# An attention and expert kernel: the setup around the first scores is put in another order

### What is the reference?

```python
xt = jnp.transpose(x, (0, 2, 1))                      # 8, 256, 128
q = xt @ Wq.T                                         # queries = keys = values
qh = q.reshape(B, T, NH, dk).transpose(0, 2, 1, 3)    # 8 heads of 16
scores = scale * jnp.einsum('bhqd,bhkd->bhqk', qh, qh)
logits = (scores * cmask + (1.0 - cmask) * NEG) * rmask
attn = jax.nn.softmax(logits, axis=-1)
ctx = jnp.einsum('bhqk,bhkd->bhqd', attn, qh)
out = ctx @ Wo.T                                      # transposed back
...
# 1024 tokens of 256: gate (32 experts, top 6), scattered to rows per expert,
# silu(x w1) * (x w3) @ w2 per expert, summed with weights, plus the shared pair
x = x + moe(out) + shared(out)
```

### What does the change do?

Four things move. On DVE, two memsets go to the very start; the mask's inverse, its sum and x_sums(0) go ahead of operands(0); and low_sums(0) goes from the end of step 1 to step 2. On PE and ACT, the turning and keeping of the gate and output weights and of the mask, and the first batch's values, go from ahead of step 0 to behind its shift and its exponent, and the first sums of masked values go from step 0 to step 1. ACT issues the loads of x and mask for batches 1 to 7 after its copy of the turned weights and not before it, and SyncE's load of the last constants goes behind that of the condition. On POOL, XI of batch 0 goes ahead of the wait for the token numbers.

```diff
--- before.py
+++ after.py
@@ -283,10 +283,10 @@
 
             sp.dma_start(WQ[:], wq).then_inc(s_wq, 16)
             sp.dma_start(C[:, 0:P], cst[:, 0:P]).then_inc(s_wq, 16)
-            sp.dma_start(C[:, C_IOTA:NCONST], cst[:, C_IOTA:NCONST]).then_inc(s_split, 16)
             sp.wait_ge(s_zero, 1)
             for n in range(2):
                 sp.dma_start(COND[32 * n:32 * n + NB, :], cond).then_inc(s_cond, 16)
+            sp.dma_start(C[:, C_IOTA:NCONST], cst[:, C_IOTA:NCONST]).then_inc(s_split, 16)
             sp.dma_start(CI[:], csti).then_inc(s_tok, 16)
             sp.dma_start(WO[:], wo).then_inc(s_wload, 16)
             sp.dma_start(GW[:], gate_w).then_inc(s_wload, 16)
@@ -319,11 +319,11 @@
             nc.gpsimd.memset(ONES[:].bitcast(F32), 1.0).then_inc(s_blank, 1)
             nc.gpsimd.memset(FILL[:], 0.0).then_inc(s_pool, 1)
             nc.gpsimd.memset(BEFORE[:].bitcast(F32), 0.0)
+            po.wait_ge(s_xm0, 1)
+            nc.gpsimd.tensor_tensor(XI[:, 0, :], X[:, 0, :], XM[:, 0, :], ALU.subtract).then_inc(s_xi, 1)
             po.wait_ge(s_tok, 16)
             po.wait_ge(s_pool, 1)
             nc.gpsimd.tensor_copy(FILL[:, :, ROW - 1], CI[:, NB:NB + 2].bitcast(F32)).then_inc(s_pre, 1)
-            po.wait_ge(s_xm0, 1)
-            nc.gpsimd.tensor_tensor(XI[:, 0, :], X[:, 0, :], XM[:, 0, :], ALU.subtract).then_inc(s_xi, 1)
 
             def mask_x(b):
 
@@ -566,7 +566,11 @@
                 for n in range(1, NB):
                     if project_step(n) == (b, j):
                         project(n, 1)
-                if b == 0 and j in (0, 3):
+                if b == 0 and j == 0:
+                    turn_setup()
+                    project_v(0)
+                if b == 0 and j in (1, 3):
+                    pe.wait_ge(s_vs, 1)
                     pe.wait_ge(s_xs, 1 + j // 2)
                     nc.tensor.matmul(ps[0:HL, B_FIN, 0:P], XS[:], WQT[:], start=True, stop=True).then_inc(s_svp, 1)
                 if j == 0 and b >= 1:
@@ -606,8 +610,6 @@
             stay_awake(B_PO, 4)
             score(0, 0)
             stay_awake(B_NM, 1, P)
-            turn_setup()
-            project_v(0)
             for b in range(NB):
                 for j in range(4):
                     step(b, j)
@@ -676,11 +678,11 @@
         def _(act):
             act.dma_start(X[:, 0, :], x[0]).then_inc(s_first, 16)
             act.dma_start(MASKB[:, 0, :], cond[0:1, :].broadcast_to([P, T])).then_inc(s_first, 16)
+            act.wait_ge(s_tset, 1)
+            nc.scalar.activation(WQT[:], ps[:, B_PJ, 0:P], ACT.Copy).then_inc(s_wqr, 1)
             act.dma_start(X[:, 1:NB, :], x[1:NB].rearrange("b p t -> p b t")).then_inc(s_x0, 16)
             act.dma_start(MASKB[:, 1:NB, :].rearrange("p b t -> p (b t)"),
                           cond.rearrange("(a b) t -> a (b t)", a=1)[:, T:NB * T].broadcast_to([P, (NB - 1) * T])).then_inc(s_mask, 16)
-            act.wait_ge(s_tset, 1)
-            nc.scalar.activation(WQT[:], ps[:, B_PJ, 0:P], ACT.Copy).then_inc(s_wqr, 1)
 
             def keep_setup():
 
@@ -773,10 +775,13 @@
 
             def step(b, j):
                 negmax(b, j)
-                if b == 0 and j in (0, 3):
+                if b == 0 and j in (1, 3):
                     double_sums(j // 2)
                 exps(b, j)
-                if b == 0 and j in (0, 3):
+                if b == 0 and j == 0:
+                    keep_setup()
+                    values(0)
+                if b == 0 and j in (1, 3):
                     masked_sums(j // 2)
                 for n in range(1, NB):
                     if project_step(n) == (b, j):
@@ -800,8 +805,6 @@
                     keep_y(b - 1)
 
             high(0)
-            keep_setup()
-            values(0)
             for b in range(NB):
                 for j in range(4):
                     step(b, j)
@@ -867,6 +870,8 @@
                 ins.then_inc(s_dve, 1)
                 dve.wait_ge(s_dve, order[0])
 
+            link(nc.vector.memset(SV[:].bitcast(F32), 0.0))
+            link(nc.vector.memset(XS[:], 0.0))
             dve.wait_ge(s_first, 32)
             nc.vector.tensor_tensor(XM[:, 0, :], X[:, 0, :], MASKB[:, 0, :], ALU.mult).then_inc(s_xm0, 1)
             dve.wait_ge(s_wq, 32)
@@ -981,26 +986,24 @@
                     context(b - 1, b >= 2)
                 if j == 3 and 2 <= b < NB - 1:
                     choose(b - 2)
+                if b == 0 and j == 2:
+                    low_sums(0)
                 low_negmax(b, j)
                 if (b, j) == (NB - 1, 3):
                     place(b - 2)
                     slots(b - 2)
-                if b == 0 and j == 1:
-                    low_sums(0)
                 if b == 0 and j == 2:
                     x_sums(1)
                 if b == 1 and j == 0:
                     low_sums(1)
 
-            operands(0)
             dve.wait_ge(s_cond, 32)
             link(nc.vector.tensor_scalar(INVC[:], COND[:], -1.0, 1.0, ALU.mult, ALU.add))
-            link(nc.vector.memset(SV[:].bitcast(F32), 0.0))
-            link(nc.vector.memset(XS[:], 0.0))
             link(nc.vector.tensor_reduce(MASKED[:], INVC[0:NB, :], AX.X, ALU.add))
             nc.vector.tensor_copy(SV[0:NB, :, :, DK:DV].rearrange("p g i d -> p (g i) d"),
                                   MASKED[:].unsqueeze(1).broadcast_to([NB, NH, 1])).then_inc(s_invc, 1)
             x_sums(0)
+            operands(0)
             for b in range(NB):
                 for j in range(4):
                     step(b, j)
```

### What did one profiled run look like?

How to read it: one execution, slowest core, us unless ns; L and a number is a source line. 1 busy time by engine, 2 the same in 40 slices (tenths; PEclk the granted TensorE clock), 3 DMA queues, 4 the chain that set the end, 5 groups by cost and what they waited for, 6 DMA issues and landing times.

```text
span 315.7 us, 6703 instructions
## 1 busy us (share of the span) xinstructions
PE 283.6 (90%) x2414; PEld 217.5 (69%) x2414; DVE 209.2 (66%) x543; ACT 161.8 (51%) x340; POOL 189.6 (60%) x177
## 2 busy tenths in 40 slices
PE   7799999999999999998799999999999999998200
PEld 5555566666666665988698888888888888887100
DVE  1646647768777785776578787777777887775013
ACT  1243465565565655663546556655665566554100
POOL 1591721174463737787105677777777888888832
PEclk9989999999999999999999999999999999999655
DMA  6999999898621312231528999999999877655667
GB/s 197 371 319 305 315 350 342 235 296 268 193 78 40 113 42 77 113 114 76 177 87 215 284 260 282 272 291 252 291 256 295 173 140 137 99 66 66 68 169 261
DMA packets 63632, 63.03 MB, mean 200 GB/s; under 512 B 5600, under 2 KB 61936, under 8 KB 63600
## 3 DMA queue, kind: packets, MB, share of 16 engines
q1 hardware_dynamic: 49648, 43.97, 46.9%
q0 software_dynamic: 11520, 15.50, 25.0%
q10 hardware_dynamic: 2432, 3.15, 3.0%
HBM read 33.96 MB, written 28.63 MB: 198 GB/s over the span
## 4 chain that ended last, share of the span: by engine, by line
PE 55%; POOL 17%; DMA 10%; issue 10%; DVE 4%; ACT 2%; SPq 1%; ACTq 0%; POOLq 0%
PE ps L1223 13%; POOL y L1172 10%; POOL expert_rows L361 5%; PE ps L1238 5%; PE ps L495 4%; PE ps L469 4%; DMA y<-O,META 4%; PE ps L1203 4%; PE ps L1242 4%; PE ps L453 4%; PE ps L504 3%; PE ps L411 3%; DMA MASKB<-in_cond 3%; PE ps L429 2%; PE ps L457 2%
## 5 line engine op out<-in xcount | busy, mean ns | idle before, releaser
L1172 POOL DMA_INDIRECT y<-O,META x64 | 105.0, 1640 | 45.0 <-ACT O L1283 25.5
L1223 PE MATMUL ps<-XTH,WUH 128*128 128x256 f32 (+1 forms) x192 | 56.3, 293 | 0.0
L361 POOL DMA_INDIRECT expert_rows<-PAY,SLOT x48 | 47.0, 980 | 15.4 <-issue 11.9
L712 ACT ACTIVATE EX<-ps 128x1024 f32<-128x1024 f32 x32 | 32.8, 1024 | 44.5 <-PE ps L469 44.5
L1223 PE MATMUL ps<-XTH,WUL 128*128 128x256 f32 (+1 forms) x192 | 53.9, 281 | 0.0
L1223 PE MATMUL ps<-XTL,WUH 128*128 128x256 f32 (+1 forms) x192 | 53.8, 280 | 0.0
L893 DVE TENSOR_REDUCE NEGMAX<-ps 128x4 f32<-128x1024 f32 x32 | 39.1, 1222 | 0.1
L1223 PEld LDWEIGHTS ps<-XTH,WUH 128*128 128x128 f32 (+1 forms) x192 | 35.6, 186 | 0.3 <-issue 0.3
L1223 PEld LDWEIGHTS ps<-XTL,WUH 128*128 128x128 f32 (+1 forms) x192 | 35.6, 185 | 0.0
L1223 PEld LDWEIGHTS ps<-XTH,WUL 128*128 128x128 f32 (+1 forms) x192 | 35.5, 185 | 0.0
L1277 ACT ACTIVATE SG<-ps 128x512 f32<-128x512 f32 x32 | 19.1, 597 | 28.7 <-PE ps L1223 28.7
(11 more groups left out here) (147 smaller groups left out, 583.4 us busy)
## 6 DMA issues: line engine op xcount, KB each, us to landing
WU<-in_L_ffn_w SPq DMA_DIRECT2D x64, 176.0 KB, 3.6
expert_rows<-FILL SPq DMA_DIRECT2D x2, 4624.0 KB, 26.5
XB<-expert_rows SPq DMA_DIRECT2D x32, 289.0 KB, 4.2
W<-in_L_ffn_w SPq DMA_DIRECT2D x32, 128.0 KB, 3.7
W<-in_L_ffn_w SPq DMA_DIRECT2D x64, 48.0 KB, 3.9
y<-ZERO SPq DMA_DIRECT2D x2, 1280.0 KB, 20.3
y<-O,META POOLq DMA_INDIRECT x64
YS<-y SPq DMA_DIRECT2D x1, 1024.0 KB, 6.5
```

The source lines that it names most:

```text
L361: po.indirect_dma_start(out=rows_dram, out_offset=bass.IndirectOffsetOnAxis(ap=SLOT[m][:, k:k + 1], axis=0), in_=PAY[m][:], in_offset=None ...
L712: nc.scalar.activation(EX[:, j].rearrange("p h k t -> p h (k t)"), scores(j % 2), ACT.Exp, scale=float(DK) ** -0.5).then_inc(s_ex, 1)
L1172: po.indirect_dma_start(out=y_dram[m % 2], out_offset=bass.IndirectOffsetOnAxis(ap=META[m][:, k, 1:2].bitcast(I32), axis=0), in_=O[m][:, k ...
L1223: ins = nc.tensor.matmul(dst, w[n][:, k].rearrange("p u n -> p (u n)")[:, a:b], xt[n][:, k, :], start=(k == 0 and w is WUH and xt is XTH), ...
```

### What were the times without the change?

| | before |
|---|---|
| times of three runs | 317.42, 317.51, 387.73 us |
| profiled execution | 317.51 us |
| its span | 315.7 us |
| mean granted TensorE clock | 0.962 |
| PE busy | 283.6 us (90%) |
| DVE busy | 209.2 us (66%) |
| ACT busy | 161.8 us (51%) |
| POOL busy | 189.6 us (60%) |
| chain that ended last | PE 55%, POOL 17%, DMA 10%, issue 10%, DVE 4%, ACT 2% |

### What was expected?

Bound by a chain through three engines: one step's scores, DVE's maxima, their turn and the shift. The 1.9 us gained is waited away and 1.6 lost: 317.5 + 1.6 = 319.1; predicted 319.0 us, range 315.9 to 321.5.

### Faster or slower?

New time over old: 1.217, so slower.

The changed kernel took 387.97 us (median of 4 executions, 386.75 to 389.36), the kernel before in the same comparison 317.42, 317.51, 321.33 and 387.73 us. Without the last of these the ratio is 1.217, with an interval of 1.206 to 1.229. The forecast of 319.0 us was far too low. One plain remark is needed to read what follows: the kernel before itself has executions near 385 us (387.73, 384.79, 384.25 and 374.48 us among 18; the other 14 lie between 316.59 and 322.20; a nineteenth, of 810.28 us, stands apart and is left out), so the executions of each experiment are listed one by one.

A forecast was written before the change was run, and what follows sets the result against it.

The forecast's parts named there:

- The first maxima come earlier, since the sum and the setup no longer stand ahead of them: First step, DVE: the first maxima can start at about 10.6 us, no longer behind the sum ending at 12.51; 1.9 us gained.
- The mask for batches 1 to 7 comes later, and DVE's second sum, which needs it, then makes the fourth step wait: Bulk loads: mask lands at 15.0 us, not 11.07; difference ready about 24.6, DVE's second sum ends near 26.6, not 24.97.
- The price of that wait, 1.9 us of gain waited away and 1.6 lost: DVE ahead of the fourth step's maxima: the late second sum uses up the 1.9 us gained and loses 1.6 us.
- What is won or lost in the first 25 us should reach the end nearly whole.: Whole kernel: later attention steps, scatters and experts hang on the early chain, so its gain or loss carries through nearly whole.
- The other side: Bulk loads: without the early crowd the mask lands by 12.5 us, the second sum doesn't wait, 1.9 us stay: 315.6 us.

### Why was the prediction wrong?

The main cause of the measured time is TensorE's clock. In the changed kernel the granted clock is 0.50 (1.2 GHz) from about 13.4 to 180.6 us, nearly the whole attention, where the kernel before has 1.00 (2.4 GHz) from 18.5 us on. The attention hangs on PE, so the same four steps (the tenth to the fourteenth) take 23.57 us in place of 13.44, and the last maxima start at 188.27 us in place of 118.76: 69.5 of the 70.1 us by which the span grew. It was shown by adding work: with nine wide products of zeros in the first step of batch 1, the changed kernel took 334.85 us in place of 387.97, because the clock rose in them and the steps behind them ran at 1.00. The Trainium skill ("TensorE: Matmul & The Clock Gate", Part 1) says that the low clock is the default and that activity releases it, and that only two levels occur. The trace agrees in that 0.50 and 1.00 are the only levels held, and in that the rise came within the dense products near 45.3 us. But PE was also busy without a break from 14 to 178 us in the changed kernel, and the clock stayed at 0.50.

Point by point:

- **The first maxima come earlier, since the sum and the setup no longer stand ahead of them.** Right, mis-sized: 1.9 us were expected, 1.2 measured (12.43 to 11.19 us), as the operands start at 9.42 us in place of 8.92. That half us isn't fixed: PE's filler products at the very start took 5.36 us here and 4.51 before, and the turn of the first weights stands behind them. In the profile of the kernel with the nine wide products, whose program is the same up to there, the first maxima start at 10.30 us, 2.1 us earlier than before.
- **The mask for batches 1 to 7 comes later, and DVE's second sum, which needs it, then makes the fourth step wait.** The mask was later than forecast. It was taken to land at 15.0 us, and landed near 18.5, 11.1 after its issue began against 8.95 before. The list of DMA issues shows what shared the engines: the token numbers, no longer behind the bulk loads, landed in 2.2 us and not 8.2, so the fill of the expert rows (2 x 4624 KB) began to be issued at 7.16 us in place of 11.32, beside the mask. The mask took 8.9 to 9.1 us in the three profiles with the loads early, and 10.3 to 14.7 us in the five with the loads late and the fill beside them. That the fill is what slows it is read from these times; no run separates it. GpSimd's difference for batches 1 to 7, which the sum adds up, was ready at 28.19 us where 24.6 was forecast, and the second sum ended at 30.25 where 26.6 was.
- **The price of that wait, 1.9 us of gain waited away and 1.6 lost.** It isn't what the changed kernel paid. By the fourth step's maxima it was 5.3 us behind, but DVE waited only 1.64 us for the difference and PE never did: at half its clock it had work of its own until the maxima were ready. The waits are seen where the clock is still full: 3.81 us ahead of the fourth step with nothing changed but the loads, 2.00 with the nine wide products. There PE also stands earlier, for batch 1's masked x, which comes from the same late mask (1.37 us and 2.63 us). The forecast put that wait at nothing.
- **"What is won or lost in the first 25 us should reach the end nearly whole."** This is the step that failed. It takes every later step to cost the same after as before. The 5.3 us by the fourth step became 69.5 us at the last, since the 28 steps between took 158.1 us in place of 93.9.
- **The other side.** A gain, to 315.6 us, was named as the strongest rival. The real one lay the other way, and the material for it was at hand: one of three executions of the kernel before took 387.73 us, and in the profile of a 317.51 us execution the clock had fallen to 0.50 from about 15 to 18.5 us. A time near 388 us was given no mechanism and lay far outside the range of 315.9 to 321.5.

Which part of the change loses the clock? The low clock is a matter of chance in this kernel, and the change moves the odds. The kernel before ended between 374 and 388 us in 4 of 18 executions. With only the bulk loads issued later it took 325.28, 339.44, 382.43 and 383.46 us; in the profile PE waited 3.81 us for the maxima behind the late sum, and the clock fell near its end. With the whole change, all four took 387 to 389. Covering PE's idle time under the first maxima with wide products, the mask still late, gave 337 to 386 us; putting the turn of the gate and output weights back there gave 333 to 383. With the idle time covered and the loads early, all four were at 323 to 333. With the loads early and the rest of the change kept, two were at 323 and 331 and two at 385 and 389.

Four executions of one kernel say little, but together they do: over 360 us took 12 of the 16 executions with the loads late (the whole change, the loads alone, the idle time covered, the weights' turn put back; the kernel with the nine wide products is not counted), and 6 of the 26 with the loads early. So the late mask makes the long time common. In the profiles with the loads late the falls of the clock stand in or just behind waits of PE for what is made from that mask, of 1.37 to 5.85 us; the changed kernel's own, at 13.4 us, is the exception. Whether the new order of the setup has a share isn't shown: the kernels with the loads early and the new order have another wait of 2.9 us, for operands held up behind the bulk loads.

Open is why the whole change took the long time in four of four, and lost the clock at 13.4 us, ahead of any wait for the mask. PE had stood 0.90 us just before, but the kernel with the nine wide products runs the same program up to 42 us, had the same wait (0.91 us), and in its profile the clock was 1.00 until about 18.4 us.

### What carries over to other kernels?

This kernel, bound by TensorE in small steps, ran the same steps at either clock. In one like it, look at the granted clock of the stretch before a change is priced, and take a single execution that is 20% longer as a warning about it. Ask of a reordering at the start not only what it gains, but whether it opens idle time on PE shortly before a long run of small products. Where that can't be avoided, a few microseconds of wide products behind the last such wait can be worth far more than they cost: here 5.5 us of them bought 53.

A load that is issued later lets others go ahead of it. Besides its own delay, price those that its absence releases: here the fill of the expert rows began to be issued 4.2 us earlier, beside the mask.

### What did the runs show of the hardware that wasn't expected?

- The same steps can run long at either level with PE busy throughout: at 0.50 from 14 to 178 us in the changed kernel, at 1.00 from 48 to 120 us in the kernel with the nine wide products. The low level can also end among them with no wide products beside it: near 130.5 us in the kernel with PE's first idle time covered and the mask late, near 149.4 us in the one with the weights' turn put back.
- PE counts as busy through the low stretch (60.00 of 60 us, 378 products) as through the full one (60.00 of 60, 668 products). The busy share doesn't tell the two apart; the count of products and the clock do.
- Half the clock didn't double the steps: the same four took 1.75 times as long (23.57 against 13.44 us).
- Executions of one program differ by up to 66 us (323.17 to 389.01 us with the loads put back early, at mean granted clocks of 0.955 and 0.757).
